# Attention scores on two row halves of TensorE, one bank and one exponential for each head

**Profile.** The page is one execution under the profiler, slowest core; times in us unless marked ns, Lnnn a source line. Parts: engine busy times, 40 slices in busy tenths (PEclk is TensorE's granted clock), DMA queues, the critical chain, the costliest instruction groups (busy, mean ns, idle before and its releaser), DMA issues. The chain is left out here.

```text
span 1343.1 us, 24119 instructions
## 1 busy us (share of the span) xinstructions
PE 1266.8 (94%) x7352; PEld 805.0 (60%) x7352; DVE 981.9 (73%) x2036; ACT 694.3 (52%) x882; POOL 189.6 (14%) x327
## 2 busy tenths in 40 slices
PE   3996899999999999999999999999999969999998
PEld 2884555555555555555555555555554358888887
DVE  6875988788888877888887788888784045665553
ACT  2331456656656664665665566566657723333332
POOL 4101430010010001001000100100110021211100
PEclk9996899999999997999999799999999979999999
DMA  2799133024005103300410320040000121111100
GB/s 74 284 304 281 17 60 60 6 52 72 6 9 91 32 2 61 65 6 15 93 22 3 64 61 6 21 94 16 2 9 6 42 72 47 47 47 47 47 16 32
DMA packets 134254, 76.90 MB, mean 57 GB/s; under 512 B 89600, under 2 KB 113152, under 8 KB 134144
## 3 DMA queue, kind: packets, MB, share of 16 engines
q1 hardware_dynamic: 134144, 75.53, 22.1%
HBM read 45.62 MB, written 29.36 MB: 56 GB/s over the span
## 5 line engine op out<-in xcount | busy, mean ns | idle before, releaser
L610 ACT ACTIVATE probs<-score_ps 128x1024 f32<-128x1024 f32 (+3 forms) x640 | 543.2, 894 | 344.6 <-PE score_ps L718 343.0
L640 DVE TENSOR_REDUCE part_max<-ring 128x1 f32<-128x512 f32 (+2 forms) x848 | 550.0, 686 | 102.6 <-PE ring L696 63.6
L696 PE MATMUL ring<-k_sb,q_sb 96*128 96x512 f32 (+3 forms) x1280 | 444.2, 401 | 18.8 <-PEq L123 11.9
L718 PE MATMUL score_ps<-q_sb,k_sb 98*128 98x512 f32 (+3 forms) x1280 | 380.9, 381 | 5.8 <-issue 5.5
L696 PEld LDWEIGHTS ring<-k_sb,q_sb 96*128 96x128 f32 x1280 | 240.5, 195 | 186.7 <-DVE part_max L640 99.3
L738 PE MATMUL out_ps<-probs,v_sb 128*32 128x512 f32 (+3 forms) x2560 | 302.6, 546 | 1.1 <-POOL probs L569 1.1
L718 PEld LDWEIGHTS score_ps<-q_sb,k_sb 98*128 98x128 f32 x1280 | 227.9, 193 | 120.3 <-ACT probs L610 67.5
L569 POOL TENSOR_SCALAR_AFFINE_SELECT probs<-probs 128x256 f32<-128x256 f32 x256 | 103.4, 408 | 793.5 <-ACT probs L610 790.7
L636 DVE CUSTOM_DVE_ANT_0 unread<-ring,mask 128x384 bf16<-128x384 f32 (+2 forms) x288 | 164.2, 599 | 44.0 <-PE ring L696 40.7
L738 PEld LDWEIGHTS out_ps<-probs,v_sb 128*32 128x32 f32 x2560 | 50.8, 108 | 104.0 <-issue 72.6
L959 ACT ACTIVATE silu<-g_ps 128x512 f32<-128x512 f32 x48 | 28.6, 596 | 114.0 <-PE u_ps L1094 114.0
(11 more groups left out here) (105 smaller groups left out, 1212.0 us busy)
## 6 DMA issues: line engine op xcount, KB each, us to landing
qk_scratch<-q_sb SPq DMA_DIRECT2D x32, 512.0 KB, 5.2
q_sb<-qk_scratch SPq DMA_DIRECT2D x192, 64.0 KB, 2.7
k_sb<-qk_scratch SPq DMA_DIRECT2D x96, 128.0 KB, 2.9
xt<-in_L_attn_x SPq DMA_DIRECT2D x8, 512.0 KB, 3.7
v_scratch<-v_sb SPq DMA_DIRECT2D x8, 512.0 KB, 5.9
v_sb<-v_scratch SPq DMA_DIRECT2D x32, 128.0 KB, 3.4
ctx_scratch<-ctx_out SPq DMA_DIRECT2D x32, 128.0 KB, 2.0
ctx_now<-ctx_scratch SPq DMA_DIRECT2D x8, 512.0 KB, 3.9
```

The source lines that it names most:

```text
L610: act.activation(probs[:, n % PRING, :, lo:CH], score_ps[pair][:, :, lo:CH], ACT.Exp, scale=SCALE).then_inc(probs_done, 1)
L640: dve.tensor_reduce(part_max[:, c % 2, heads[0]:heads[-1] + 1, t, x], bank[:, 0:len(heads) * n].rearrange("p (h q) -> p h q", q=n), AX.X, ...
L696: mm = pe.matmul(bank[:, e * n:(e + 1) * n], q[0:ROWS, h, q_at:q_at + P], keys[0:ROWS, h // 2, x * CH:x * CH + n], start=(e == 0), stop=Tr ...
L718: mm = pe.matmul(score_ps[pair][:, e, lo:CH], ops[b].k[0:ROWSM, pair, jj * P:(jj + 1) * P], ops[b].q[0:ROWSM, 2 * pair + e, c * CH + lo:(c ...
```

**Timings so far.**

| what | value |
|---|---|
| time, median of three | 1346.44 us (1343.94 to 1346.92) |
| span of the profiled execution | 1343.1 us |
| TensorE matmuls busy | 1266.8 us, 94% |
| TensorE weight loads busy (beside matmuls) | 805.0 us, 60% |
| VectorE busy | 981.9 us, 73% |
| ScalarE busy | 694.3 us, 52% |
| GpSimd busy | 189.6 us, 14% |

**Reference program.**

```python
x = x + attn(layernorm(x)); x = x + ffn(layernorm(x))
# attn, for each batch entry and head
scores = q @ k.T * 16 ** -0.5          # 2048 x 2048, masked to keys <= queries
ctx    = softmax(scores) @ v           # 2048 x 16
out    = concat(ctx) @ W_comp + b_comp
```

**Change tried.** Each head's three terms now stand on 48 partitions of their own: even heads of a pair from partition 0, odd heads from partition 64, with no rows of zeros. q and k share one tile, and the row maxima go to rows 48 and 49 of each half. A bank of the ring belongs to one head, or to heads of the same half; the list of ring work is made of groups of two, one for each half. The combined maxima of several heads with their mask matmul are gone: every diagonal tile is masked on VectorE, head by head. Each head's transposed scores have a bank, a semaphore count and an exponential of their own, where two heads had shared a pair of banks and one exponential. The order of a step on TensorE is now: a ring matmul, three heads' scores, a ring matmul, the fourth head's scores, a ring matmul, the weighing, the rest of the ring.

```diff
-PAIR = 2 * HD
-ROWS = 3 * PAIR
+HALF = P // 2
+ROWS = 3 * HD
+TERMS = ((0, 0), (0, 1), (1, 0))
-QK_LOADS, V_LOADS = 9 * 16, 16
+QK_LOADS, V_LOADS = 12 * 16, 16
+SLOTS = UH
...
+    def q(self, h, rows, toks):
+        at = HALF * (h % 2)
+        return self.qk[at:at + rows, 0, h // 2, toks]
...
+        for r, term in enumerate(TERMS):
+            for x, part in enumerate(term):
...
+                for e in range(2):
+                    row = HALF * e + HD * r
+                    sp.dma_start(self.qk[row:row + HD, x, :, here].bitcast(F32), rows[e]).then_inc(self.loaded[c], 16)
...
-            events += [("scores", c, t, (h,), x) for h in range(UH) for x in range(c)]
-            n = {0: UH, 1: 2 if c else 1}.get(t, 1)
-            events += [("scores", c, t, tuple(range(h, h + n)), c) for h in range(0, UH, n)]
...
+            groups += [[("scores", c, t, (h + e,), x) for e in range(2)] for x in range(c) for h in range(0, UH, 2)]
+            if c and t < 2:
+                groups.append([("scores", c, t, (e, e + 2), c) for e in range(2)])
+            else:
+                groups += [[("scores", c, t, (h + e,), c) for e in range(2)] for h in range(0, UH, 2)]
...
-        score_ps = [ctx.enter_context(nc.psum_tensor(f"score_ps{p}", [P, 2, CH], F32)) for p in range(PAIRS)]
+        score_ps = banks(nc, ctx, "score_ps", SLOTS)
...
-                    for pair in range(PAIRS):
-                        n = PAIRS * j + pair
-                        act.wait_ge(scores_full, s * (PAIRS * JU) + (n + 1))
-                        if pair == 0:
+                    for h in range(UH):
+                        act.wait_ge(scores_full, s * (UH * JU) + (UH * j + h + 1))
+                        if h == 0:
                             act.wait_ge(pv_done, s * JU + (j + 1))
-                        act.activation(probs[:, n % PRING, :, lo:CH], score_ps[pair][:, :, lo:CH], ACT.Exp,
+                        act.activation(probs[:, (PAIRS * j + h // 2) % PRING, h % 2, lo:CH], score_ps[h][:, lo:CH], ACT.Exp,
                                        scale=SCALE).then_inc(probs_done, 1)
...
-                masked = kind == "scores" and event[4] == c and len(event[3]) == 1
+                masked = kind == "scores" and event[4] == c
...
+                    for e, h in enumerate(heads):
+                        here, to = slice(e * n, (e + 1) * n), part_max[:, c % 2, h, t, x:x + 1]
+                        if masked:
+                            read = dve.tensor_tensor_reduce(unread[:, k % RING, here], bank[:, here], consts.mask[:, CH - n:CH],
+                                                            1.0, NEG, ALU.add, ALU.max, to)
+                        else:
+                            read = dve.tensor_reduce(to, bank[:, here], AX.X, ALU.max)
+                    read.then_inc(ring_free, 1)
...
-                    if x == c and len(heads) > 1:
-                        last_keys = bank[:, 0:len(heads) * n].rearrange("p (h k) -> p h k", k=n)[:, :, n - P:n]
-                        mm = pe.matmul(last_keys, consts.ident_r[:], consts.mask_r[:, None, :].to_broadcast([P, len(heads), P]),
-                                       start=False, stop=True, skip_group_check=True)
...
-                pe.wait_ge(probs_done, s * (PAIRS * JU) + (n - PAIRS + 1 + SC))
-                for e in range(2):
-                    mm = pe.matmul(score_ps[pair][:, e, lo:CH], ops[b].k[0:ROWSM, pair, jj * P:(jj + 1) * P],
-                                   ops[b].q[0:ROWSM, 2 * pair + e, c * CH + lo:(c + 1) * CH], start=True, stop=True)
-                mm.then_inc(scores_full, 1)
+                pe.wait_ge(probs_done, s * (UH * JU) + (n - SLOTS + 1 + SC))
+                pe.matmul(score_ps[h][:, lo:CH], ops[b].k(h, ROWSM, slice(jj * P, (jj + 1) * P)),
+                          ops[b].q(h, ROWSM, slice(c * CH + lo, (c + 1) * CH)), start=True, stop=True).then_inc(scores_full, 1)
...
-                    scores(s, b, c, jj, 0)
+                    now = [e for group in now for e in group]
                     fills(now[0:1])
-                    scores(s, b, c, jj, 1)
-                    fills(now[1:3])
+                    for h in range(UH - 1):
+                        scores(s, b, c, jj, h)
+                    fills(now[1:2])
+                    scores(s, b, c, jj, UH - 1)
+                    fills(now[2:3])
                     if len(pending) > LAG:
                         weigh(*pending.pop(0))
                     fills(now[3:])
```

More of the change, by code:

```diff
@@ L91, in __init__ @@
         self.b = b
-        self.q = sbuf(nc, ctx, f"q_sb{b}", [P, UH, S], F32R)
-        self.k = sbuf(nc, ctx, f"k_sb{b}", [P, PAIRS, S], F32R)
+        self.qk = sbuf(nc, ctx, f"qk_sb{b}", [P, 2, PAIRS, S], F32R)
         self.v = sbuf(nc, ctx, f"v_sb{b}", [P, KT, UH, VW])
@@ L96, in __init__, with k, max_rows @@
         self.v_loaded = [ctx.enter_context(nc.semaphore(f"v_loaded{b}_{c}")) for c in range(QC)]
+    def q(self, h, rows, toks):
+        at = HALF * (h % 2)
+        return self.qk[at:at + rows, 0, h // 2, toks]
+    def k(self, h, rows, toks):
+        at = HALF * (h % 2)
+        return self.qk[at:at + rows, 1, h // 2, toks]
+    def max_rows(self, h, toks):
+        at = HALF * (h % 2) + ROWS
+        return self.qk[at:at + 2, 0, h // 2, toks]
     def load(self, sp, qk_scratch, v_scratch, g, c):
@@ L101, in load @@
         toks = slice(b * S + c * CH, b * S + (c + 1) * CH)
[L102 to L109, removed]
-                    for e in range(2):
-                        row = PAIR * r + HD * e
-                        sp.dma_start(self.q[row:row + HD, e:UH:2, here].bitcast(F32), rows[e]).then_inc(self.loaded[c], 16)
+        for r, term in enumerate(TERMS):
+            for x, part in enumerate(term):
+                rows = qk_scratch[part, bass.ds(x * D + g * (UH * HD), UH * HD), toks].rearrange(
+                    "(pair e r) t -> e r pair t", e=2, r=HD)
+                for e in range(2):
+                    row = HALF * e + HD * r
+                    sp.dma_start(self.qk[row:row + HD, x, :, here].bitcast(F32), rows[e]).then_inc(self.loaded[c], 16)
         sp.dma_start(self.v[:, c * CT:(c + 1) * CT, :, 0:HD].rearrange("p t h d -> p (t h) d"),
@@ L139, in project @@
         xT_lo = sbuf(nc, ctx, "xT_lo", [P, 2, KD, CH], F32R)
-        qk_now = [unit1.q[:, 2 * b:2 * b + 2, :].rearrange("p x (m t) -> p x m t", m=QKT) for b in range(2)]
+        qk_now = [unit1.qk[:, b].rearrange("p x (m t) -> p x m t", m=QKT) for b in range(2)]
         qk_hi, qk_lo = [[qk_now[b][:, part] for b in range(2)] for part in range(2)]
@@ L155, in project @@
         v_full, v_done = sem("v_full"), sem("v_done")
-        mask_zero, mask_made, rounded = sem("mask_zero"), sem("mask_made"), sem("rounded")
-        q_zero, k_ones, v_zero, v_ones = sem("q_zero0"), sem("k_ones0"), sem("v_zero0"), sem("v_ones0")
+        mask_zero, mask_made = sem("mask_zero"), sem("mask_made")
+        k_ones, v_zero, v_ones = sem("k_ones0"), sem("v_zero0"), sem("v_ones0")
         block = ctx.enter_context(nc.Block())
@@ L226, in _ @@
             pool.wait_ge(mask_made, 1)
[L228 to L231, removed]
+            inverse_deviation(0)
+            pool.memset(unit0.qk[:, 1].bitcast(F32), 1.0).then_inc(k_ones, 1)
+            inverse_deviation(1)
+            pool.memset(unit0.v[:], 0.0).then_inc(v_zero, 1)
             inverse_deviation(2)
[L233 to L237, removed]
             pool.wait_ge(v_zero, 1)
@@ L369, in maxima_events @@
     for c in range(QC):
-        events = []
+        groups = []
         for t in range(CT):
-            events += [("scores", c, t, (h,), x) for h in range(UH) for x in range(c)]
-            n = {0: UH, 1: 2 if c else 1}.get(t, 1)
-            events += [("scores", c, t, tuple(range(h, h + n)), c) for h in range(0, UH, n)]
-        at = [len(events) * i // (CT * (c + 1)) for i in range(CT * (c + 1) + 1)]
-        steps += [events[lo:hi] for lo, hi in zip(at, at[1:])]
+            groups += [[("scores", c, t, (h + e,), x) for e in range(2)] for x in range(c) for h in range(0, UH, 2)]
[3 more added lines that the diff above has]
+                groups += [[("scores", c, t, (h + e,), c) for e in range(2)] for h in range(0, UH, 2)]
+        at = [len(groups) * i // (CT * (c + 1)) for i in range(CT * (c + 1) + 1)]
+        steps += [groups[lo:hi] for lo, hi in zip(at, at[1:])]
     return steps
@@ L388, in ring_events @@
         u, a = divmod(i + LEAD, JU)
-        now = [] if last and u else [(u, e) for e in maxima[a]]
+        now = [] if last and u else [[(u, e) for e in group] for group in maxima[a]]
         for c in range(QC):
@@ L392, in ring_events @@
             if a == end % JU and not (last and u - end // JU > 0):
-                now.append((u - end // JU, ("max_rows", c)))
+                now.append([(u - end // JU, ("max_rows", c))])
             if i == start and not (first and c == 0):
```

(70 more changed lines are left out.)

5 lines of the change are left out of this document (removed).

**After the run.** Run time went down by 4.1%.

| | before | after |
|---|---|---|
| time, median of four | 1346.11 us | 1294.33 us |
| lowest to highest | 1343.94 to 1346.92 | 1282.43 to 1309.84 |
| ratio, 95% interval | | 0.9588, 0.9532 to 0.9643 |
| span of the profiled execution | 1343.1 us | 1286.7 us |

A forecast was written before the change was run, and what follows sets the result against it. TensorE bounds attention at 2.88 us per step; with overlapping row halves VectorE becomes the limit at 2.68 us with waits. Savings of 64 us over 320 steps and some 7 us ahead of them give 1275 us, between 1243 and 1320.

The forecast's parts named there:

- instead of 64: Attention steps: 320 steps, each 0.20 us shorter, were to save 64 us.
- the step at 2.68 us: Attention step after the change: VectorE's 2.50 us plus 0.18 us of waits, down from 2.88 us.
- 0.18 us of mutual waits: Attention step: 0.18 us added for three engines waiting on each other through three ring banks.
- VectorE's 2.50: VectorE's work per attention step, forecast to rise from 2.37 by 0.13 to 2.50 us and become the limit.
- the 2.88 that the forecast started from: Attention step before the change: 750 us held about 260 steps of 2.88 us, paced by TensorE.
- 28 more masked reads: VectorE, per 40 steps: 28 masked reads (12.0 us) replace ten combined maxima (6.9 us), adding 0.13 us per step.
- ScalarE was to go to 2.2 us: ScalarE per attention step: from 1.74 to about 2.2 us, each exponential becoming one of 512 at 595 ns.
- TensorE was to need about 2.2 us per step: Attention step: score matmuls fall from about 2.4 us to about half; with 1.06 us of context matmuls, roughly 2.2 us.
- the way to be slower: Row halves do not overlap or TensorE's clock falls when idle: step stays 2.88 us, kernel 1362 us; slower had 0.12.
- The 7 us: Steps ahead of the 320, also taken as limited by TensorE: some 7 us more saved.

**Why the prediction was right, and where its sum was off.**

The forecast was 1275 us, in a range from 1243 to 1320, with TensorE as the limit that row halves would lift; 1294.33 us were measured. The direction, the mechanism and the range held. That the time came so near is in part luck: with the clock up the steps gained more than forecast (81.8 us instead of 64), and the lower clock, for which the sum had no term, took some of it back, so that two misses offset each other.

**Main cause, shown.** Matmuls on two row halves. With the row halves undone (and with them only their loads and rows of zeros), everything else of the change left in, the kernel took 1333.52 us and a unit of 40 steps 111.4 us, against 102.0 with them and 112.9 in the kernel before. With the halves kept and the exponentials, banks and order of before put back, the unit stayed at 102.0 us and the kernel at 1292.52. So a bank and an exponential for each head do nothing measurable, and moving the masks off TensorE with the rest is worth 1.5 us of a unit. That the halves act by overlap is read from the trace: two ring matmuls of 512 columns take 0.50 us, as one alone; 62 of the 320 score matmuls of a unit begin within 20 ns of the one before, with full rows none; and the time from a step's first score matmul to its first context matmul adds up to 65.5 us of a unit, with full rows to 75.9: 10.4 us less, where the whole unit is 9.4 us shorter. With neighbours mostly set on the same half the unit stayed at 102.6 us, but 43 such overlaps were left; no run took all of them away while it kept the halves.

The Trainium skill says in "TensorEngine Tiling (Array Packing)", section Key Properties, that different tiles can load weights and multiply in parallel; the 0.50 us for two agree.

**The step, gain forecast too small.** The prediction put the step at 2.68 us, by adding 0.18 us of mutual waits to VectorE's 2.50. With the clock up it is 102.0 / 40 = 2.55 us, against 2.82 before (the 2.88 that the forecast started from held two loop starts of some 8 us). It is 0.24 us above VectorE's busy time, so the waits were if anything larger than the 0.18. Three terms of the sum were mis-sized:
- VectorE was to go from 2.37 to 2.50 us per step for 28 more masked reads in a unit. Its busy time fell instead, to 92.50 / 40 = 2.31 us. The records of the reads are as long as forecast, but the prediction added whole lengths to a busy time in which overlaps count once. In a run a read of 128 columns takes 0.21 us where its records add up to 0.365, one of 256 columns 0.34 instead of 0.498, and six maxima of 512 columns 3.77 us, 0.63 each, where one record takes 0.68. By these spacings the masked reads in place of the combined maxima cost some 1.2 us of a unit (an estimate), where 5.1 were forecast.
- ScalarE was to go to 2.2 us and went to 74.11 / 40 = 1.85: four exponentials in a run take 2.06 us, 0.52 each, where the sum had taken the length of one alone, 0.595.
- TensorE was to need about 2.2 us per step, half of 2.4 us of score matmuls and 1.06 of context matmuls. Before the change those two would add up to 3.46 us, more than the step of 2.88 itself: the 0.64 us for two score matmuls holds the end of the second, which the next one overlaps, and they begin only 0.23 us apart. From a step's first score matmul to its first context matmul it was 1.95 us and became 1.64, waits included. What TensorE alone needs now, no run shows.

**The clock, left out.** The prediction named a falling clock only as the way to be slower, with the step staying at 2.88 us, and had no term for it beside the gain. That step failed. At the higher clock the seven units and three chunks between the first copy of context and the last are 81.8 us shorter; 16.0 us of that were lost again in the units and 8.1 ahead of the first step, so that, with 1.4 behind the last copy, 56.4 were left in the profiled execution (not each of the 16.0 was traced to a fall; two loop starts, which the kernel before has too, hold a part). Ahead of the first step, from 125 to 195 us, the granted clock was 0.50 where the kernel before had 0.91; with full rows it was 0.91 again, and the first copy of context came at 180.0 us instead of 189.8. The 7 us that the prediction expected to win in that stretch, as limited by TensorE there too, were thus a loss of 8; it named no row for them, and before the change TensorE was busy in 63.66 of these 70 us and VectorE in 63.54, so that neither set the pace alone. Idling, which the prediction named as what would bring the clock down, fits the start of this fall (in both kernels it came with some 12 us without a matmul) but not its length: with row halves it stayed at 0.50 with TensorE busy in 65.82 of 70 us. In the loop one fall alone stretched the same 207 matmuls from 31.4 to 39.7 us. The scatter goes with the clock too: the changed kernel took 1282.43 us at a mean clock of 0.921, 1288.5 at 0.916, 1300.15 at 0.904 and 1309.84 at 0.894, while the four executions with full rows lay within 0.7 us at 0.970 to 0.974.

**Open.** Why the clock stays low with row halves. With the score matmuls ahead of the first step issued twice (TensorE busy in 69.81 of 70 us) it was still 0.50, and so it was with matmuls on all 128 rows set between them, so that the two forms took turns. Whether few rows, the changes of form or the loads that came with the halves keep it down, the runs do not separate.

**What to carry to other kernels.**

Where TensorE sets the pace with matmuls of at most half the rows, put neighbours on the two row halves before refining banks and waits: here it took 9.4 us off a unit of 111.4, and the finer handshake nothing. Then look at the granted clock by stretches, and compare the same work at both levels: up to 24 of 82 us went there, and no busy share showed it. When sizing an engine that will run without gaps, take its work from runs of back-to-back instructions, not from the mean length of one.

**What the runs showed of the hardware.**

- A TensorE whose records fill the time need not get the higher clock: 69.81 of 70 us busy with matmuls of 48 rows and transposes, at 0.50.
- Matmuls of different forms stand in line: matmuls of 512 columns on 128 rows and on 48 rows in turn began 0.72 us apart at the lower clock, where eight on 48 rows among themselves took 0.40 each. The Trainium skill says in "TensorEngine Tiling (Array Packing)", section Key Properties, that a change of tiling mode drains the engine; the spacing agrees.
- Two matmuls on the two row halves begin 3 ns apart, and together take the 0.50 us of one; on full rows the next began some 0.23 us later.
- Instructions of VectorE and ScalarE that follow each other overlap at their ends: 0.63 us each for maxima whose records last 0.68, 0.52 for exponentials of 0.606, and 0.21 for masked reads of 128 columns whose two records add up to 0.365.
